# Row loads of a three-layer graph kernel issued by ScalarE, and the last layer's row sums from pair six

## The chip, the cores and the metric

The kernel runs on one core of a Trainium2 chip. The core has TensorE (PE in the profile) for matmuls, VectorE (DVE), ScalarE (ACT), GpSimd (POOL) and SyncE (SP), each with its own in-order stream of instructions; they meet through semaphores. Transfers between HBM and SBUF are started by an instruction of SP, ACT or POOL and carried out by 16 DMA engines. The metric is the device time of one execution in microseconds (us). Before the change it is 1209.71 us, the median of 3 runs (1209.67 to 1210.03).

## The reference

`x` is 4096 x 256 and `adj` is 4096 x 4096, float32. Stripped of its set-up the computation is:

```python
h = jnp.maximum(_layernorm(x, axis=-1), 0.0)
# two graph layers: relu(concat([h, adj @ h]) @ W), with W1 and then W2
x = x + _L0_gnn_ref(h, adj, W1, W2)
h = jnp.maximum(_layernorm(x, axis=-1), 0.0)
# the hypergraph layer
head = (adj > 0).astype(adj.dtype)
head = head / jnp.maximum(jnp.sqrt(jnp.sum(head * head, axis=-1, keepdims=True)), 1e-12)
inc = adj + head
x = x + (inc @ h) / jnp.sum(inc, axis=-1, keepdims=True)
```

So the matrix is multiplied three times, and the last layer also needs, for each of its 4096 rows, the count of its positive entries (for `head`) and the plain sum of the row (for the divisor).

## The kernel before

**Layers, blocks, chunks.** Each of the three products runs over 8 blocks `b` of 512 rows of `adj`, and each block over 16 chunks of 256 of the summed index. A chunk of the transposed matrix is a tile `raw` of 128 x 1024 (512 KB). The code counts blocks through all layers by `q` and chunks by `n` or `c`; the first graph layer is `q` = 0 to 7. In the last layer two chunks go together as a pair `i`, eight pairs to a block (`NP`), 64 in all.

**Two-part precision.** ACT copies each chunk into the short float32r format (`hi`, in `split_chunk` and `split_pair`), DVE forms the remainder (`lo` = raw - hi, in `lo_of`), and PE does three matmuls for each 128 x 512 piece: hi by hi, hi by lo and lo by hi (lines 1088 to 1090, in `three`), 12 to a chunk and 24 to a pair. `hi` has places for three chunks (or pairs), `lo` for two: ACT may split pair `i` once PE is done with pair `i - 3`, DVE once PE is done with pair `i - 2`. DVE further counts positive entries in the first layer (`count_chunk`, line 816), and in the last layer adds the scaled mask to the pairs whose `inc` was not stored in the second layer: `step(i + 2)` and `add(i + 1)` ahead of the split of pair `i` (lines 875 and 880). Pairs 0, 1, 2 and 4 of the last layer's first block come ready made from `inc_mem`; pairs 3, 5, 6 and 7 take both operations.

**Row sums.** For the divisor the matrix is read once more in its natural layout, `adj_rows`: 32 row tiles of four pieces (128 x 1024, 512 KB), 64 pieces "early" in the first layer and 64 "late" in the last. ACT sums each piece by a copy with an accumulator (`sum_early` and `sum_late`, lines 654 and 661), which raises the semaphore `rows_used`. Early pieces use two places (`nat` and `xblk`), late ones four (`rows_late`, `LATE_RING`). `early_at(j)` and `late_at(j)` are the chunk and the pair after whose split ACT sums piece `j`. The early sums stand on average 1.7 chunks apart. The late ones stand after pairs 1 to 48 (two of them for pair 0 are also taken after pair 1), since the loop asks for `late_at(late) <= i and i`.

**Who issues the loads.** SP issues the chunk and pair loads (`load` and `load_pair`, lines 334 and 372; the next chunk five chunks ahead, the next pair six pairs ahead, once DVE has split what lay there) and, between them, the row loads (`load_early_rows`, line 380, and `load_late_rows`, line 389). A row load waits until the sum that used its place last is done. The first four late loads stand behind pair 4's load and wait for the end of the second layer, as pair 4's load itself does.

**Start of the last layer.** Between its first pairs the kernel also finishes the second layer: DVE takes the last block's result (`take_x`, line 909, at pair 0), PE transposes it after pair 1 (`turn_x`, line 1158), DVE takes its statistics after splitting pair 2 (`ln_stats`, line 757), ACT the root at pair 3 and the normalized values at pair 4 (`norm_x`, `g_hi_of_x`), and DVE their remainder after pair 5.

Of the kernel before, what the change touches and what calls it, by code (L numbers as in the profile page):

```python
# [12 lines left out]
CW = CT * BW  # L13
NC = N // (P * CT)
CHUNKS = NB * NC
# [36 lines left out]
EARLY_TILES = ROW_TILES // 2  # L52
PARTS = 4
PIECES = EARLY_TILES * PARTS
# [7 lines left out]
def early_at(j):  # L62

    return NC + 1 + (107 * j) // (PIECES - 1)


def late_at(j):

    return (49 * j) // PIECES


def gnn_kernel(nc, adj_t, adj_rows, x_rows, x_cols, w, out, h_mem, x1_mem, rn_mem, rd_mem, inc_mem):
# [3 lines left out]
    with ExitStack() as ctx:  # L76
# [249 lines left out]
        def _(sp):  # L326
# [46 lines left out]

            def load_early_rows(j):
                if j == 0:
                    sp.wait_ge(w_lo_ready, 4)
                if j >= 2:
                    sp.wait_ge(rows_used, j - 1)
                tile, part = j // PARTS, j % PARTS
                sp.dma_start(rows_early[j % 2], adj_rows[tile, :, part * CW:(part + 1) * CW]  # L380
                             ).then_inc(rows_full[j % 2], 16)

            def load_late_rows(j):
                if j < LATE_RING:
                    sp.wait_ge(chunk_done, 2 * CHUNKS)
                else:
                    sp.wait_ge(rows_used, PIECES + j - LATE_RING + 1)
                tile, part = EARLY_TILES + j // PARTS, j % PARTS
                sp.dma_start(rows_late[:, j % LATE_RING, :], adj_rows[tile, :, part * CW:(part + 1) * CW]
                             ).then_inc(late_full[j % LATE_RING], 16)  # L390

            def store_head(b):
# [13 lines left out]

            early = late = 0
            for n in range(NC, 2 * CHUNKS):
                load(n)
                while early < PIECES and early_at(early) + 1 <= n:  # L410
                    load_early_rows(early)
                    early += 1
            for i in range(4):
                load_pair(i)
            for i in range(4, NB * NP):
                load_pair(i)
                while late < PIECES and (late < LATE_RING or late_at(late - LATE_RING) + 6 <= i):
                    load_late_rows(late)
                    late += 1
            for k in range(K):  # L420
# [127 lines left out]
        def _(act):  # L548
# [97 lines left out]
            def norm_sqrt(number):  # L646
                act.wait_ge(cols_step, 6 * number + 1)
                group = NORM_GROUPS[number]
                nc.scalar.activation(col_b[:, group], col_a[:, group], ACT.Sqrt).then_inc(norm_root, 1)

            def sum_early(j):
                tile, part = j // PARTS, j % PARTS
                act.wait_ge(rows_full[j % 2], 16 * (j // 2 + 1))
                nc.scalar.activation(rows_early[j % 2], rows_early[j % 2], ACT.Copy,  # L654
                                     accum_out=early_sums[:, tile, part:part + 1]).then_inc(rows_used, 1)
# [48 lines left out]

            early = late = 0
            for q in range(1, 2 * NB):
                for c in range(NC):
# [6 lines left out]
                    while early < PIECES and early_at(early) <= n:  # L714
                        sum_early(early)
                        early += 1
                    if (q, c) == (5, 5):
                        norm_sqrt(0)
# [8 lines left out]
            for i in range(NB * NP):  # L727
                split_pair(i)
                if i == LAST_ROOT:
                    ln_root(NB + LN_HEAD, IT)  # L730
                if i == LAST_NORM:
                    for part in range(2):
                        norm_x(2 * NB, part)
                    g_hi_of_x(2 * NB)
                while late < PIECES and late_at(late) <= i and i:
                    sum_late(late)
                    late += 1
                if i == 3 * NP + 4:
                    take_row(4, row_late)
# [548 lines left out]
```

## Time and profile before

| what | value |
|---|---|
| median of 3 runs | 1209.71 us |
| the profiled execution: its time, and its span in the trace | 1206.91 us, 1205.1 us |
| PE busy, of the span | 1161.6 us (96%) |
| DVE busy | 991.4 us (82%) |
| ACT busy | 626.1 us (52%) |
| DMA, mean over the span | 302 GB/s |

The profile is of one execution. Its slices show PE busy in nine tenths or more of nearly all of the span, and DVE at seven to nine tenths. A matmul's recorded length (0.39 us) overlaps the next one's; PE starts one every 0.227 us, so that a chunk is 2.72 us of PE and a pair 5.45 us. What can be won is therefore read from the places where PE has a gap, and from what ended each gap; the other engines' idle time matters only where it leads to one.

### The profile page before, as it was taken

The numbers are of one execution on the slowest core, as the hardware profiler recorded it, in microseconds if no ns is written. First come the engines' busy times: TensorE is split into PE (matmuls) and PEld (weight loads), VectorE is DVE, ScalarE is ACT, GpSimd is POOL, SyncE is SP. The second block draws the span as 40 slices with busy tenths as digits, with TensorE's granted clock in tenths as the row PEclk, the third lists the DMA queues.
The fourth block names the chain that finished last, engine by engine and source line by source line (L and its number), as shares of the span: only waits on it lengthen the run. The fifth ranks groups of instructions, "written<-read, shape, count | busy, mean of one in ns | idle before, by whom it ended". The sixth has DMA issues, their size and how long they took to land.

```text
span 1205.1 us, 14873 instructions
## 1 busy us (share of the span) xinstructions
PE 1161.6 (96%) x5349; PEld 965.7 (80%) x5349; DVE 991.4 (82%) x917; ACT 626.1 (52%) x827; POOL 59.6 (5%) x112
## 2 busy tenths in 40 slices
PE   4999999999999999999999999999799999999997
PEld 3887878787787878888888888888678888888886
DVE  6977878668787777889888889887898888989886
ACT  5555555555565543345544544545666665655331
POOL 1000000000000000010000000000000000000000
PEclk9999999999999999999999999999999999999999
DMA  9778878888788967898999999999999999998631
GB/s 359 237 242 296 308 283 314 299 315 285 290 306 298 335 239 267 286 328 295 322 332 310 319 313 315 331 306 359 395 356 330 360 365 337 362 371 294 224 135 61
DMA packets 102120, 363.83 MB, mean 302 GB/s; under 512 B 11232, under 2 KB 11296, under 8 KB 102048
## 3 DMA queue, kind: packets, MB, share of 16 engines
q1 hardware_dynamic: 88400, 314.09, 72.7%
q0 software_dynamic: 13648, 48.80, 11.5%
q8 instruction: 43, 0.70, 0.2%
q14 instruction: 29, 0.24, 0.1%
HBM read 305.14 MB, written 57.70 MB: 301 GB/s over the span
## 4 chain that ended last, share of the span: by engine, by line
PE 88%; DVE 6%; ACT 2%; issue 2%; DMA 1%; SPq 0%; DVEq 0%; ACTq 0%
PE main L1088 28%; PE main L1090 28%; PE main L1089 28%; DVE lo L749 2%; DVE acc L816 1%; PE made L1090 1%; DMA rows_late<-adj_rows 1%; PE made L1088 1%; ACT hi L668 1%; PE made L1089 1%; DVE stats L757 1%; DVE lo_last L749 1%; ACT g_hi L560 1%; PE made L1158 1%; ACT x_all L566 0%
## 5 line engine op out<-in xcount | busy, mean ns | idle before, releaser
L1090 PE MATMUL main<-lo,g_hi 128*128 128x512 f32 x1280 | 498.9, 390 | 0.0
L1088 PE MATMUL main<-hi,g_hi 128*128 128x512 f32 x1200 | 470.3, 392 | 12.2 <-DVE lo L749 12.2
L1089 PE MATMUL main<-hi,g_lo 128*128 128x512 f32 x1200 | 467.1, 389 | 0.0
L668 ACT ACTIVATE hi<-raw 128x1024 fp32r<-128x1024 f32 x256 | 270.3, 1060 | 301.1 <-PE main L1090 249.0
L749 DVE TENSOR_TENSOR lo<-raw,hi 128x1024 fp32r<-128x1024 f32 x256 | 312.7, 1221 | 89.5 <-PE main L1090 86.7
L1090 PEld LDWEIGHTS main<-lo,g_hi 128*128 128x128 f32 x1280 | 240.6, 188 | 50.8
L1088 PEld LDWEIGHTS main<-hi,g_hi 128*128 128x128 f32 x1200 | 225.3, 188 | 62.4 <-ACT hi L668 14.5
L1089 PEld LDWEIGHTS main<-hi,g_lo 128*128 128x128 f32 x1200 | 225.4, 188 | 45.2
L816 DVE SCALAR_TENSOR_TENSOR acc<-raw,acc 128x1024 f32<-128x1024 f32 x120 | 146.0, 1217 | 0.7
L1088 PE MATMUL main<-hi_last,g_hi 128*128 128x512 f32 x336 | 132.1, 393 | 9.9 <-DVE lo_last L749 5.1
L1089 PE MATMUL main<-hi_last,g_lo 128*128 128x512 f32 x336 | 131.3, 391 | 0.0
L1090 PE MATMUL main<-lo_last,g_hi 128*128 128x512 f32 x256 | 99.6, 389 | 0.0
L1088 PEld LDWEIGHTS main<-hi_last,g_hi 128*128 128x128 f32 x336 | 63.5, 189 | 24.8 <-issue 11.6
L661 ACT ACTIVATE rows_late<-rows_late 128x1024 f32<-128x1024 f32 x64 | 66.9, 1046 | 13.7 <-DMA rows_late<-adj_rows 13.3
L1089 PEld LDWEIGHTS main<-hi_last,g_lo 128*128 128x128 f32 x336 | 63.5, 189 | 13.1
L749 DVE TENSOR_TENSOR g_lo<-made,g_hi 128x1024 fp32r<-128x1024 f32 x12 | 14.7, 1223 | 53.4 <-ACT g_hi L560 53.4
L682 ACT ACTIVATE hi_last<-raw_last 128x2048 fp32r<-128x2048 f32 x20 | 38.3, 1916 | 35.5 <-PE main L1090 30.7
L1090 PEld LDWEIGHTS main<-lo_last,g_hi 128*128 128x128 f32 x256 | 48.1, 188 | 10.0
L862 DVE TENSOR_TENSOR made<-raw,made 128x1024 f32<-128x1024 f32 x46 | 56.0, 1217 | 0.0
L855 DVE SCALAR_TENSOR_TENSOR made<-raw,rn_row 128x1024 f32<-128x1024 f32 x41 | 49.9, 1217 | 0.0
L441 POOL DMA_DIRECT2D h_old<-h_mem x32 | 17.1, 536 | 484.2 <-PE main L1090 347.6
L654 ACT ACTIVATE nat<-nat 128x1024 f32<-128x1024 f32 x32 | 33.5, 1048 | 3.6 <-DMA nat<-adj_rows 3.6
(144 smaller groups left out, 1098.4 us busy)
## 6 DMA issues: line engine op xcount, KB each, us to landing
raw<-adj_t SPq DMA_DIRECT2D x280, 512.0 KB, 5.8
rows_late<-adj_rows SPq DMA_DIRECT2D x64, 512.0 KB, 8.0
inc_mem<-made SPq DMA_DIRECT2D x46, 512.0 KB, 6.6
h_old<-h_mem POOLq DMA_DIRECT2D x32, 512.0 KB, 6.6
nat<-adj_rows SPq DMA_DIRECT2D x32, 512.0 KB, 6.0
xblk<-adj_rows SPq DMA_DIRECT2D x32, 512.0 KB, 5.6
raw_first<-inc_mem SPq DMA_DIRECT2D x22, 512.0 KB, 5.8
raw_first<-adj_t SPq DMA_DIRECT2D x22, 512.0 KB, 5.8
```

Source lines behind the costliest of these rows:

```text
L441: pool.dma_start(h_old[:, :, :].bitcast(f32), h_mem[layer_of(q), q % NB, k, :, :, :]).then_inc(h_loaded, 16)
L654: nc.scalar.activation(rows_early[j % 2], rows_early[j % 2], ACT.Copy, accum_out=early_sums[:, tile, part:part + 1]).then_inc(rows_used, 1)
L661: nc.scalar.activation(rows, rows, ACT.Copy, accum_out=late_sums[:, tile, part:part + 1]).then_inc(rows_used, 1)
L668: nc.scalar.activation(hi_at(n), raw_at(n), ACT.Copy).then_inc(hi_ready, 1)
L682: nc.scalar.activation(hi_pair(i), pair_at(i), ACT.Copy).then_inc(hi_ready, 2)
L749: return nc.vector.tensor_tensor(dest, value, high.bitcast(f32), ALU.subtract)
L816: ins = nc.vector.scalar_tensor_tensor(out=acc[:, :], in0=raw_at(n), scalar=0.0, in1=acc[:, :], op0=ALU.is_gt, op1=ALU.add)
L855: nc.vector.scalar_tensor_tensor(out=wide(made_place[place]), in0=wide(raw_at(n)), scalar=0.0, in1=scale_of(q), op0=ALU.is_gt, op1=ALU.mul ...
L862: nc.vector.tensor_tensor(place, raw_at(n), place, ALU.add).then_inc(made_ready, 1)
L1088: nc.tensor.matmul(dest, stationary[HI], moving[HI], start=start, stop=False)
L1089: nc.tensor.matmul(dest, stationary[LO], moving[HI], start=False, stop=False)
L1090: return nc.tensor.matmul(dest, stationary[HI], moving[LO], start=False, stop=stop)
```

## The change

The early and late row loads leave SP's stream for ACT's. Early loads 0 and 1 stand ahead of the first layer's second block, and load `j + 2` stands right behind sum `j`; late loads 0 to 3 stand behind the split of pair 2, and load `j + 4` right behind sum `j`. Each waits for the sum that frees its place, which for every load but the first ones is the sum just ahead of it in the same stream. The late sums begin after pair 5, the sixth pair, instead of pair 1, and their spacing is 45/64 instead of 49/64 of a pair, so that the last comes after pair 49 instead of pair 48.

```diff
 def late_at(j):
-    return (49 * j) // PIECES
+    return (45 * j) // PIECES
...
@@ block.sync
-            def load_early_rows(j):
...
-            def load_late_rows(j):
...
-                while early < PIECES and early_at(early) + 1 <= n:
-                    load_early_rows(early)
-                    early += 1
...
-                while late < PIECES and (late < LATE_RING or late_at(late - LATE_RING) + 6 <= i):
-                    load_late_rows(late)
-                    late += 1
...
@@ block.scalar
+            def load_early_rows(j):
+                if j >= 2:
+                    act.wait_ge(rows_used, j - 1)
+                else:
+                    act.wait_ge(w_lo_ready, 4)
+                tile, part = j // PARTS, j % PARTS
+                act.dma_start(rows_early[j % 2], adj_rows[tile, :, part * CW:(part + 1) * CW]
+                              ).then_inc(rows_full[j % 2], 16)
+
+            def load_late_rows(j):
+                if j < LATE_RING:
+                    act.wait_ge(chunk_done, 2 * CHUNKS)
+                else:
+                    act.wait_ge(rows_used, PIECES + j - LATE_RING + 1)
+                tile, part = EARLY_TILES + j // PARTS, j % PARTS
+                act.dma_start(rows_late[:, j % LATE_RING, :], adj_rows[tile, :, part * CW:(part + 1) * CW]
+                              ).then_inc(late_full[j % LATE_RING], 16)
...
             early = late = 0
+            for j in range(2):
+                load_early_rows(j)
...
                         sum_early(early)
                         early += 1
+                        if early + 1 < PIECES:
+                            load_early_rows(early + 1)
...
                 split_pair(i)
+                if i == 2:
+                    for j in range(LATE_RING):
+                        load_late_rows(j)
...
-                while late < PIECES and late_at(late) <= i and i:
+                while late < PIECES and late_at(late) + 5 <= i:
                     sum_late(late)
                     late += 1
+                    if late + LATE_RING <= PIECES:
+                        load_late_rows(late + LATE_RING - 1)
```

ACT's stream at the start of the last layer before the change, from the split of pair 1 (`hi_last<-raw_first`) to that of pair 4; the rows with `late_sums` are the row sums:

```order
L682 ACTIVATE hi_last<-raw_first 128x2048 [waits chunk_done,pair_full1]
L661 ACTIVATE rows_late,late_sums<-rows_late 128x1024 [waits late_full0]
L661 ACTIVATE rows_late,late_sums<-rows_late 128x1024 [waits late_full1]
L661 ACTIVATE rows_late,late_sums<-rows_late 128x1024 [waits late_full2]
L682 ACTIVATE hi_last<-raw 128x2048 [waits chunk_done,pair_full2]
L661 ACTIVATE rows_late,late_sums<-rows_late 128x1024 [waits late_full3]
L682 ACTIVATE hi<-raw 128x2048 [waits chunk_done,inc_ready]
L557 ACTIVATE root<-var 128x4 [waits var_ready]
L661 ACTIVATE rows_late,late_sums<-rows_late 128x1024 [waits late_full0]
L661 ACTIVATE rows_late,late_sums<-rows_late 128x1024 [waits late_full1]
L682 ACTIVATE hi_last<-raw_last 128x2048 [waits chunk_done,pair_full4]
```

Here ACT splits pair 2 only after three sums, each of which waits for its own load.

The same stretch of ACT's stream in the changed kernel:

```order
L675 ACTIVATE hi_last<-raw_first 128x2048 [waits chunk_done,pair_full1]
L675 ACTIVATE hi_last<-raw 128x2048 [waits chunk_done,pair_full2]
L641 DMA rows_late<-adj_rows 128x1024 [waits chunk_done] x4
L675 ACTIVATE hi<-raw 128x2048 [waits chunk_done,inc_ready]
L532 ACTIVATE root<-var 128x4 [waits var_ready]
L675 ACTIVATE hi_last<-raw_last 128x2048 [waits chunk_done,pair_full4]
```

The split of pair 2 follows that of pair 1 directly, and the four first row loads stand behind it.

ACT's stream in the first layer before the change, at the second block's chunks 1 to 3, with the result's copy `h_new` and two early sums:

```order
L668 ACTIVATE hi<-raw 128x1024 [waits chunk_done,raw_full2]
L589 ACTIVATE h_new<-main 128x1024 [waits chunk_done]
L654 ACTIVATE nat,early_sums<-nat 128x1024 [waits rows_full0]
L668 ACTIVATE hi<-raw 128x1024 [waits chunk_done,raw_full3]
L654 ACTIVATE xblk,early_sums<-xblk 128x1024 [waits rows_full1]
L668 ACTIVATE hi<-raw 128x1024 [waits chunk_done,raw_full4]
```

Here nothing but the sums stands between the splits.

The same stretch in the changed kernel:

```order
L661 ACTIVATE hi<-raw 128x1024 [waits chunk_done,raw_full2]
L564 ACTIVATE h_new<-main 128x1024 [waits chunk_done]
L647 ACTIVATE nat,early_sums<-nat 128x1024 [waits rows_full0]
L632 DMA nat<-adj_rows 128x1024 [waits rows_used]
L661 ACTIVATE hi<-raw 128x1024 [waits chunk_done,raw_full3]
L647 ACTIVATE xblk,early_sums<-xblk 128x1024 [waits rows_full1]
L632 DMA xblk<-adj_rows 128x1024 [waits rows_used]
L661 ACTIVATE hi<-raw 128x1024 [waits chunk_done,raw_full4]
```

Behind each sum stands a load that waits for that sum to be complete, and the next split stands behind the load.

## Rows read from the trace of the kernel before

**Rows 1.** Waits of PE, whole run: who waited for whom; us, times, longest us.

```profile
PE main L1088 <- DVE lo L749: 17.0, 10, 3.1
PE main L1088 <- DVE lo_last L749: 5.1, 3, 2.3
```

**Rows 2.** Timeline of PE: start us, us, engine, line, operation [idle before, releaser].

```profile
846.20 0.47 PE L1088 MATMUL main<-hi_last,g_hi 128*128 128x512 f32 x1 [1.72 <-DVE lo_last L749]
851.77 1.04 PE L1158 MATMUL made<-ident,xblk 128*128 128x128 f32 x8
855.95 0.76 PE L1088 MATMUL main<-hi_last,g_hi 128*128 128x512 f32 x1 [3.15 <-DVE lo L749]
...
876.99 0.47 PE L1088 MATMUL main<-hi_last,g_hi 128*128 128x512 f32 x1 [1.14 <-DVE lo_last L749]
...
1184.56 0.47 PE L1088 MATMUL main<-hi_last,g_hi 128*128 128x512 f32 x1 [2.27 <-DVE lo_last L749]
```

**Rows 3.** Chain of work that ended last, start of the last layer.

```profile
840.93 9.48 DMA rows_late<-adj_rows
```

**Rows 4.** Timeline of ACT, start of the last layer.

```profile
839.16 1.92 ACT L682 ACTIVATE hi_last<-raw_first 128x2048 fp32r<-128x2048 f32 x1 [1.74 <-PE main L1090]
846.68 1.06 ACT L661 ACTIVATE rows_late<-rows_late 128x1024 f32<-128x1024 f32 x1 [5.60 <-DMA rows_late<-adj_rows]
...
851.49 1.90 ACT L682 ACTIVATE hi_last<-raw 128x2048 fp32r<-128x2048 f32 x1
```

**Rows 5.** Timeline of DVE, start of the last layer.

```profile
845.98 2.28 DVE L880 TENSOR_TENSOR raw<-raw,step 128x2048 f32<-128x2048 f32 x1
853.51 2.29 DVE L749 TENSOR_TENSOR lo<-raw,hi_last 128x2048 fp32r<-128x2048 f32 x1 [5.25 <-ACT hi_last L682]
855.72 1.42 DVE L757 BATCH_NORM_STATS2 stats<-made 128x6 f32<-128x256 f32 x4
...
859.94 2.28 DVE L749 TENSOR_TENSOR lo_last<-raw,hi 128x2048 fp32r<-128x2048 f32 x1
...
867.73 2.28 DVE L749 TENSOR_TENSOR lo<-raw_last,hi_last 128x2048 fp32r<-128x2048 f32 x1
...
874.55 2.28 DVE L749 TENSOR_TENSOR lo_last<-raw_last,hi_last 128x2048 fp32r<-128x2048 f32 x1
```

**Rows 6.** Stretches: stretch, its length, busy us of each engine, granted clock, DMA share, GB/s.

```profile
855.00:858.00 3.00, 2.05 (x5) 1.69 (x6) 2.93 (x12) 1.43 (x2) 0.00 (x0) 0.62 1.03 412
```

**Rows 7.** Timeline of SP, start of the last layer.

```profile
839.98 1.88 SPq L389 DMA_DIRECT2D rows_late<-adj_rows  x4
```

**Rows 8.** Issues of row loads by line: ns of one, least, median and most.

```profile
L389 SPq DMA_DIRECT2D rows_late<-adj_rows x64: 328/430/996, 840.0 to 1094.6; - x64
L380 SPq DMA_DIRECT2D xblk<-adj_rows x32: 327/423/1606, 92.0 to 434.4; - x32
```

**Rows 9.** Timeline of ACT, first layer, second block.

```profile
98.36 1.05 ACT L654 ACTIVATE nat<-nat 128x1024 f32<-128x1024 f32 x1
99.31 0.19 ACT L654 ACTIVATION_READ_ACCUMULATOR nat<-nat 128x1 f32 x1
99.40 1.05 ACT L668 ACTIVATE hi<-raw 128x1024 fp32r<-128x1024 f32 x1
...
114.46 1.06 ACT L668 ACTIVATE hi<-raw 128x1024 fp32r<-128x1024 f32 x1 [1.87 <-PE main L1090]
```

**Rows 10.** Timeline of DVE, first layer, second block.

```profile
101.20 1.22 DVE L749 TENSOR_TENSOR lo<-raw,hi 128x1024 fp32r<-128x1024 f32 x1
...
106.88 1.22 DVE L816 SCALAR_TENSOR_TENSOR acc<-raw,acc 128x1024 f32<-128x1024 f32 x1
```

**Rows 11.** Timeline of SP, first layer, second block.

```profile
93.89 3.08 SPq L334 DMA_DIRECT2D raw<-adj_t  x2
```

**Rows 12.** Chunk loads of the first layer (90 to 440 us).

```profile
DMA to landing us min/median/max: 3.4/5.3/9.0
```

**Rows 13.** Timeline of ACT, middle of the last layer, behind two sums.

```profile
1019.06 1.92 ACT L682 ACTIVATE hi<-raw 128x2048 fp32r<-128x2048 f32 x1 [1.44 <-PE main L1090]
```

More of the change, by code:

```diff
@@ L372, in load_pair @@
                     sp.dma_start(pair_at(i)[:, s, :], source).then_inc(pair_full[i % PAIR_RING], 16)
-            def load_early_rows(j):
[L375 to L381, printed above, removed]
-            def load_late_rows(j):
[L384 to L390, printed above, removed]
             def store_head(b):
@@ L405, in _ @@
                 load(n)
-            early = late = 0
             for n in range(NC, 2 * CHUNKS):
                 load(n)
-                while early < PIECES and early_at(early) + 1 <= n:
-                    load_early_rows(early)
-                    early += 1
             for i in range(4):
```

## The prediction

> **What bounds the kernel now.** I read the shares first, then who PE waited for, then the chain of waits, and only then the timelines around PE's gaps. PE is busy for 96% of the span, so there is little to win, and it lies in named places. PE's waits on the main products come to 22.1 us, all of them for DVE's remainder `lo` [rows 1]. Most of the first line are seven or eight alike gaps of the first layer; at the start of the last layer stand four gaps, of which 1.72, 3.15 and 1.14 us are shown [rows 2] (the fourth lies between the last two). The chain of waits runs there through a row load of 9.48 us [rows 3], which makes the start of the last layer the stage that this change touches.
>
> The reader should see this there. ACT finishes splitting pair 1 at 839.16 + 1.92 = 841.08, then stands 5.60 us for the first row load, sums three pieces, and splits pair 2 only at 851.49 [rows 4]. DVE, done with pair 3's addition at about 848.2 (it starts at 845.98, and the next operation of such a run can start 2.2 us later), stands 5.25 us for that split [rows 5]. PE stands 3.15 us for DVE in turn [rows 2], and after it its granted clock has a mean of 0.62 over 855 to 858 [rows 6]: part of that stretch runs at the lower of the two levels, 1.2 instead of 2.4 GHz. From 855.72 on DVE works without a stop until pair 5 is split at 874.55 + 2.28 = 876.83; PE starts pair 5 at 876.99 [rows 2, 5]. So what counts until then is when DVE's unbroken run begins.
>
> **The start of the last layer.** The three sums and their wait go from between the splits of pairs 1 and 2. The split of pair 2 then stands right behind that of pair 1, 841.1 to 843.0, earlier than DVE wants it. DVE's `lo` of pair 2 follows pair 3's addition at 848.2 and ends at 850.5, so its wait of 5.25 us goes. What is late next is PE: DVE's statistics need the transposes of the second layer's last result, which stand behind pair 1 on PE and end at 851.77 + 1.04 = 852.81 [rows 2]. DVE waits for them from 850.5, a new wait of some 2.3 us, and starts the statistics at 852.8 instead of 855.72. The shift is 2.9 us, not 5.25. Behind it the run of DVE is the same (its operations depend on pair loads and splits that lie earlier by as much or more), so `lo` of pair 3 ends at 859.94 + 2.28 - 2.9 = 859.3, of pair 4 at 867.1, of pair 5 at 873.9 [rows 5].
>
> PE by these times: pair 2 starts without a gap at 852.7 and ends at 858.1 (5.45 us a pair at full clock); gaps of about 1.2 us before pair 3, 2.3 before pair 4, 1.3 before pair 5, which starts at 874.1 instead of 876.99. The gaps after pair 1 thus still sum to about 4.8 us; the gain is that PE reaches pair 5 2.9 us earlier. The lower clock behind the 3.15 us gap goes with that gap, but it brings nothing more, because DVE, not PE, sets pair 5's start. A gap of 2.27 us at 1184.56 has a first matmul of 0.47 us, as the gaps of 1.72 and 1.14 us have, where the one behind 3.15 us takes 0.76 [rows 2]; if the new 2.3 us gap did bring the low level, the next gap would take up 1.3 us of it.
>
> **The four first loads.** SP spent 1.88 us on them between the loads of pairs 4 and 5 [rows 7]; pairs 5 to 7 are now issued up to that much earlier. ACT spends about as much after 843.0, up to 844.9, and its next split, of pair 3, cannot start before that pair's addition ends at 848.2 [rows 5]. Its cost is nothing; if the issues took as long as the longest row, 4 x 1.6 us, ACT would be free at 849.4, and `lo` of pair 3 would still be 7 us away. The first sum now stands behind the split of pair 5, which itself waits for an addition behind pair 3's remainder (859.3): at least 14 us after the issue, for a load that took 9.48 us [rows 3].
>
> **Sixty-odd waits and issues on each of two stretches of ACT.** No row shows a load issued by ACT. The nearest are SP's issues of the same transfers: 0.33 us at least, a median of 0.42 to 0.43, 1.61 at most [rows 8]. The wait for the sum just ahead also takes away the overlap with the next operation: a sum starts at 98.36, its accumulator is read by 99.31 + 0.19 = 99.50, and the split starts at 99.40 [rows 9], so 0.10 us. I take w = 0.43 + 0.10 = 0.53 us for each load, with bounds of 0 (it lies in a wait that ACT has anyway; a gain is excluded, as ACT only gets more to do) and 1.71.
>
> In the first layer the tightest place I find is the sum behind `h_new`. The next split ends at 100.45 there, and DVE starts its remainder at 101.20, held by its own work [rows 9, 10]. That covers 0.75 us; w of 0.53 fits. Such a sum stands in five blocks. The gaps of 1.7 us in this layer begin with a split for which ACT stood 1.87 us on PE [rows 9], so a load ahead of it is hidden too. In the last layer, behind two sums, ACT stood 1.44 us on PE [rows 13]; two loads take 1.06. A split there may even be late: PE lets it go one pair, 5.45 us, before it lets DVE go, and it lasts 1.92. So these cost nothing at w = 0.53. Moving the last sum from pair 48 to 49 leaves one whole pair to the degrees that follow pair 50. What SP no longer waits for in the first layer brings nothing: no gap of PE there is ended by a transfer.
>
> The sum is -2.9 us. The profiled execution took 1206.91 us, with 1.81 us around its span of 1205.1, so it would take 1204.0. The median shown stands 2.80 us above that execution; with the same distance the median after is 1209.71 - 2.9 = **1206.8 us**.
>
> **Row loads in a queue of their own.** In rows, a chunk load of the first layer lands 3.4 to 9.0 us after its issue [rows 12]; the second load of the pair issued from 93.89 is out by 96.97 and first read at 106.88, 9.9 us later [rows 10, 11]. If a row load shared the engines with it that would have stood behind it, the longer of both would end later by one load, 0.524 MB at 412 GB/s [rows 6], 1.3 us: only the slowest landings, 9.0 + 1.3, then pass 9.9, by 0.4 us. The Trainium skill (DMA: Bandwidth & Descriptors, section Queues, rings and completion order) states that SP and ACT each own a row of rings on the same 16 engines and that an engine goes round between rows with work; the mixing in this paragraph is what follows by it. No row of this trace shows it.
>
> **Rivals.**
> - *The gain shrinks.* The first row loads and pairs 4 to 7 all fall between 839 and 846 us, about 6 MB with the store of the last block. At 412 GB/s [rows 6] that is some 15 us, until about 854, and pair 5's mask step is due behind the statistics, near 855. Mixed with row loads, pair 5 could come 0.5 to 2 us late, on DVE's unbroken run; or the first layer's sums cost some 0.2 us in each of five blocks. For it speaks that the engines are full there, against it that pair 5 is issued earlier than before. The median would be 1207.4 to 1209.5, about 1208.2 us.
> - *Slower: ACT becomes the bound of the last layer.* Its place is pairs 5 to 49, its price w. There ACT does per pair one split, 1.92 us, and 64/45 = 1.42 sums of 1.14 us, each with a load: 1.92 + 1.42 x (1.14 + w) passes 5.45 us from w = 1.34 on. At w = 1.6 it is 5.81, 0.36 us over, and 45 pairs make 16 us; less about 3.5 us that the split's lead covers and the 2.9 won, the median would be 1219 us. Just above the point it is a few us, 1210 to 1213. For it speaks only the longest issue [rows 8], against it the median.
> - *More is won.* If pairs 5 to 7, issued earlier, or the freed ACT let DVE's run pass more quickly, up to the 1.3 us gap before pair 5 would go too: 1205.5 us. Against it: DVE's run has no idle time left in it to win.
>
> **How the numbers follow.** The forecast has 0.57, the smaller gain 0.24, the slower case 0.12 and the larger gain 0.07. The forecast's own range is 1206.2 to 1207.4. The range that should hold 8 in 10 leaves out most of the slower case and the extremes of the others: 1205.6 to 1210.4. A change of 0.2%, 2.4 us, is about what a measurement of this kernel can tell from none. Faster than 1207.3 are nearly all of the forecast (0.51) and the larger gain (0.07), together 0.58; within it the rest of the forecast, the smaller gain and the mildest slower cases, 0.30; slower 0.12.
>
> **What would show it.** Right: no wait of ACT for a row load at the start of the last layer; the split of pair 2 directly behind pair 1's; DVE's long wait there for PE's transposes, about 2.3 us, in place of 5.25 for ACT; no stretch of low clock; PE at pair 5 near 874. Unchanged gaps of about 1.7 us in the first layer's blocks. Wrong: issues on ACT above 1 us, new gaps of PE at the blocks' second and third chunks, DVE waiting for a pair load between 853 and 875, or PE idle in the middle of the last layer behind a late split.

## The result and the profile after

| | before | after |
|---|---|---|
| median, us | 1209.12 (1206.83 to 1211.12, 20 runs) | 1205.50 (1203.82 to 1209.38, 20 runs) |
| ratio | 1 | 0.9976, interval 0.9967 to 0.9985 |
| profiled execution, us | 1206.91 | 1207.84 |
| its span, us | 1205.1 | 1206.0 |

The changed kernel is faster by 0.24% (0.15 to 0.33%), which is 2.9 us of 1209.12 (1.8 to 4.0). The two medians lie 3.6 us apart, a quotient of 0.9970; the ratio comes from all runs of both kernels, and its interval holds that too. The profiled execution is nevertheless 0.9 us longer than that of before. So the two traces can't be compared by their spans; each stage has to be compared from its own start. First the page of after: the span, the engines, and the two queues that SP and ACT issue into.

```profile
span 1206.0 us, 14873 instructions
PE 1165.0 (97%) x5349; PEld 968.5 (80%) x5349; DVE 991.6 (82%) x917; ACT 628.1 (52%) x827; POOL 59.6 (5%) x112
...
q1 hardware_dynamic: 69968, 246.97, 57.8%
q10 hardware_dynamic: 18432, 67.12, 15.2%
```

The row loads now go through a queue of their own, q10. Before, q1 carried it all, 72.7% of the engines' time; now it is 57.8 and 15.2. The number of instructions is unchanged.

Timeline of PE, start of the last layer and the gap near its end, to be held against [rows 2]:

```profile
848.26 0.47 PE L1090 MATMUL main<-hi_last,g_hi 128*128 128x512 f32 x1 [1.52 <-DVE lo_last L751]
853.80 1.04 PE L1160 MATMUL made<-ident,xblk 128*128 128x128 f32 x8
854.59 0.47 PE L1090 MATMUL main<-hi_last,g_hi 128*128 128x512 f32 x1
861.52 0.47 PE L1090 MATMUL main<-hi,g_hi 128*128 128x512 f32 x1 [1.21 <-DVE lo_last L751]
869.31 0.47 PE L1090 MATMUL main<-hi_last,g_hi 128*128 128x512 f32 x1 [2.06 <-DVE lo L751]
...
876.52 0.39 PE L1090 MATMUL main<-hi_last,g_hi 128*128 128x512 f32 x1
...
1183.89 0.47 PE L1090 MATMUL main<-hi_last,g_hi 128*128 128x512 f32 x1 [2.26 <-DVE lo_last L751]
```

PE was done with pair 0 at 848.26 - 1.52 = 846.74, and before at 846.20 - 1.72 = 844.48. This execution thus comes 2.26 us later into the last layer; all but about 0.1 us of that it lost in the first layer, below. With 2.26 taken off, every step can be compared. Pair 2 follows the transposes without a gap (it had 3.15 us), the gaps ahead of pairs 3 and 4 are 1.21 and 2.06, and the last gap ends at 1183.89 - 2.26 = 1181.63, where it ended at 1184.56: 2.9 us earlier. Pair 5 starts at 876.52, with no gap ahead of it.

Timeline of DVE in the same place, against [rows 5]:

```profile
850.23 2.29 DVE L751 TENSOR_TENSOR lo<-raw,hi_last 128x2048 fp32r<-128x2048 f32 x1
854.87 1.42 DVE L759 BATCH_NORM_STATS2 stats<-made 128x6 f32<-128x256 f32 x4 [2.35 <-PE made L1160]
...
873.71 2.28 DVE L751 TENSOR_TENSOR lo_last<-raw_last,hi_last 128x2048 fp32r<-128x2048 f32 x1
```

The 5.25 us of waiting for ACT's split are gone, and in their place DVE stands 2.35 us for PE's transposes. The difference of the two, 2.90, is the gain in this stage.

Timeline of ACT, first the start of the last layer, against [rows 4 and 7] (ACTq is ACT's sequencer, which issues transfers), then behind the split of pair 5:

```profile
841.42 1.92 ACT L675 ACTIVATE hi_last<-raw_first 128x2048 fp32r<-128x2048 f32 x1 [1.74 <-PE main L1092]
841.55 2.02 ACTq L641 DMA_DIRECT2D rows_late<-adj_rows  x4
843.24 1.90 ACT L675 ACTIVATE hi_last<-raw 128x2048 fp32r<-128x2048 f32 x1
...
867.10 1.04 ACT L654 ACTIVATE rows_late<-rows_late 128x1024 f32<-128x1024 f32 x1
...
868.26 0.34 ACTq L641 DMA_DIRECT2D rows_late<-adj_rows  x1
868.64 1.06 ACT L654 ACTIVATE rows_late<-rows_late 128x1024 f32<-128x1024 f32 x1 [0.41 <-ACT rows_late L654]
```

The split of pair 2 stands right behind that of pair 1. The four loads stand behind that split in the program, and yet they are issued from 841.55 on, while the split of pair 1 is still running and that of pair 2 has not begun: the sequencer is ahead of the engine, and issues loads whose wait is already met while the engine works. Where a load waits for the sum just ahead, ACT itself stands still, as before 868.64. In the first layer the sum behind `h_new` shows the same [rows 9 for before]:

```profile
98.56 1.05 ACT L647 ACTIVATE nat<-nat 128x1024 f32<-128x1024 f32 x1
...
99.73 0.33 ACTq L632 DMA_DIRECT2D nat<-adj_rows  x1
100.16 1.06 ACT L661 ACTIVATE hi<-raw 128x1024 fp32r<-128x1024 f32 x1 [0.47 <-ACT nat L647]
```

From the sum's start to the next operation's it is 1.60 us, and was 1.04 [rows 9]. A load behind a sum costs ACT 0.56 us here.

Issues by line, ns of one (least, median, most):

```profile
L641 ACTq DMA_DIRECT2D rows_late<-adj_rows x64: 334/334/677, 841.5 to 1092.1; - x64
L632 ACTq DMA_DIRECT2D nat<-adj_rows x32: 334/334/378, 89.5 to 424.0; - x32
```

An issue on ACT takes 0.334 us (median). On SP [rows 8] shows medians of 0.42 and 0.43, but only for two of the three destinations; the loads into `nat` have 0.342 before the change:

```profile
L380 SPq DMA_DIRECT2D nat<-adj_rows x32: 327/342/1358, 89.3 to 429.8; - x32
```

And the four first loads, issued in a row, take ACT a median of 0.444 us each. So these rows don't show that ACT issues faster than SP. Then stretches of the last layer, with the columns of [rows 6]; the first is the one that had the low clock before:

```profile
855.00:858.00 3.00, 3.00 (x15) 2.45 (x14) 2.93 (x11) 1.05 (x2) 0.00 (x0) 1.00 1.02 416
870.00:874.00 4.00, 4.00 (x13) 3.07 (x12) 3.87 (x3) 2.55 (x2) 0.00 (x0) 0.57 0.90 296
...
1184.00:1186.00 2.00, 2.00 (x6) 1.57 (x7) 2.00 (x2) 0.00 (x0) 0.00 (x0) 0.57 0.06 18
1186.00:1189.00 3.00, 3.00 (x12) 2.36 (x11) 2.14 (x1) 1.91 (x1) 0.00 (x0) 0.72 0.00 0
```

The low level of the clock has left 855 to 858. It now stands behind the gaps of 2.06 and 2.26 us, in parts of 870 to 874 and of 1184 to 1189.

This also tells why the profiled execution of after is the longer one. Up to 1183.89 it is 0.67 us ahead of before (1184.56), which is 2.26 us lost in the first layer less 2.93 won. Its end is 0.9 us behind (1206.0 against 1205.1), so some 1.6 us go after the last gap, where the clock is low in this execution and was not in that of before.

What it lost in the first layer lies in the sixth block. Timeline of ACT there, then of PE, then the stretch behind the gap:

```profile
314.09 1.06 ACT L647 ACTIVATE nat<-nat 128x1024 f32<-128x1024 f32 x1 [1.62 <-DMA nat<-adj_rows]
319.74 1.06 ACT L647 ACTIVATE xblk<-xblk 128x1024 f32<-128x1024 f32 x1 [1.92 <-DMA xblk<-adj_rows]
```

```profile
327.00 0.47 PE L1090 MATMUL main<-hi,g_hi 128*128 128x512 f32 x1 [2.25 <-DVE lo L751]
```

```profile
329.00:333.00 4.00, 4.00 (x15) 3.16 (x14) 2.64 (x4) 1.06 (x1) 0.00 (x0) 0.76 0.86 324
```

ACT stood for two row loads, so its sums and the work behind them were late; PE's gap is 2.25 us instead of about 1.7, and the low clock follows it, a mean of 0.76 over 329 to 333. Whether this belongs to the change or to this one execution is what two of the experiments ask.

### The profile page after: what moved, and what is told of

Same layout as the page of the kernel before. It is cut to its first block, busy times and chain, and to the rows that moved or that the text cites. A ratio compares the mean times of both kernels' runs of the same rounds, so it can differ in the third digit from the quotient of the medians.

```text
span 1206.0 us, 14873 instructions
## 1 busy us (share of the span) xinstructions
PE 1165.0 (97%) x5349; PEld 968.5 (80%) x5349; DVE 991.6 (82%) x917; ACT 628.1 (52%) x827; POOL 59.6 (5%) x112
## 3 DMA queue, kind: packets, MB, share of 16 engines
q1 hardware_dynamic: 69968, 246.97, 57.8%
q10 hardware_dynamic: 18432, 67.12, 15.2%
## 4 chain that ended last, share of the span: by engine, by line
PE 88%; DVE 6%; ACT 3%; issue 2%; DMA 1%; ACTq 0%; DVEq 0%
PE main L1090 28%; PE main L1092 28%; PE main L1091 28%; DVE lo L751 1%; DVE acc L818 1%; ACT hi L661 1%; DMA xblk<-adj_rows 1%; DVE stats L759 1%; DVE lo_last L751 1%; PE made L1092 1%; PE made L1090 1%; PE made L1091 1%; ACT g_hi L535 1%; PE made L1160 1%; ACT x_all L541 0%
## 5 line engine op out<-in xcount | busy, mean ns | idle before, releaser
L1092 PEld LDWEIGHTS main<-lo_last,g_hi 128*128 128x128 f32 x256 | 48.3, 189 | 10.1
```

The source lines that it names most:

```text
L1092: return nc.tensor.matmul(dest, stationary[HI], moving[LO], start=False, stop=stop)
```

## The experiments

Each run was compared with runs of the kernel before on the same chip. Theory A, the prediction's: the whole gain is the later start of the last layer's sums, and which engine issues the loads is worth nothing by itself. Theory B: the gain comes from SP, which no longer carries the row loads. Theory C says that ACT's loads in the first layer brought the lateness in its sixth block. Theory D says that this lateness is the chance of one execution; theory E, that pair 5's load lands late beside the row loads, hidden by DVE's new wait; theory F, that the pair loads alone make it late.

**The later start alone, loads left on SP.** On the kernel before:

```
-    return (49 * j) // PIECES
+    return 5 + (45 * j) // PIECES
```

> Both row loads stay on SP; only the late sums begin after pair 5 and stand 45/64 of a pair apart. Theory A (the gain is the split of pair 2 that no longer stands behind three sums): DVE's wait of 5.25 us for that split goes, DVE waits some 2.3 us for PE's transposes, and the time is 2.9 us below the kernel before, ratio about 0.9976, as in the change. Theory B (the gain is that SP no longer carries the row loads, so that pairs come sooner): at most 0.5 us is won, ratio 0.9995 to 1.0.

Measured: 1206.01 us (1203.72 to 1209.24, 12 runs), ratio 0.9976 (0.9965 to 0.9987), the ratio of the whole change. Timeline of PE, then of DVE, then the line of ACT's waits for the rows (us, times, longest):

```profile
859.14 0.47 PE L1088 MATMUL main<-hi,g_hi 128*128 128x512 f32 x1 [1.21 <-DVE lo_last L749]
866.93 0.47 PE L1088 MATMUL main<-hi_last,g_hi 128*128 128x512 f32 x1 [2.07 <-DVE lo L749]
873.76 0.47 PE L1088 MATMUL main<-hi_last,g_hi 128*128 128x512 f32 x1 [1.11 <-DVE lo_last L749]
```

```profile
852.49 1.43 DVE L757 BATCH_NORM_STATS2 stats<-made 128x6 f32<-128x256 f32 x4 [2.38 <-PE made L1158]
```

```profile
ACT rows_late L661 <- DMA rows_late<-adj_rows: 41.3, 18, 5.6
```

The wait of 2.38 us, the three gaps and pair 5's start at 873.76 are what the prediction named (2.3; 1.2, 2.3 and 1.3; 874.1). One line of code makes all of the gain, and theory B falls. ACT stands 41.3 us for row loads in this profile, and it costs nothing that can be measured: ACT has the time to spare.

**The loads on ACT, the sums where they were.** On the changed kernel:

```
-    return (45 * j) // PIECES
+    return (49 * j) // PIECES
...
-                if i == 2:
+                if i == 0:
                     for j in range(LATE_RING):
...
-                while late < PIECES and late_at(late) + 5 <= i:
+                while late < PIECES and late_at(late) <= i and i:
```

> Both row loads on ACT, but the late sums begin after pair 1 and stand 49/64 of a pair apart as before; the first four late loads stand behind the split of pair 0. Theory A: ACT still waits some 5 us for the first row load between the splits of pairs 1 and 2, DVE waits about 5 us for pair 2's split, and the time is that of the kernel before within 0.5 us, ratio 0.9995 to 1.0005, or up to 1.5 us above it if the loads on ACT cost something in the first layer. Theory B: 2 us or more below.

Measured: 1210.16 us (1209.34 to 1213.79, 11 runs), ratio 1.0011 (1.0002 to 1.0020). Timelines of DVE, PE and ACT:

```profile
854.83 2.29 DVE L751 TENSOR_TENSOR lo<-raw,hi_last 128x2048 fp32r<-128x2048 f32 x1 [6.68 <-ACT hi_last L675]
```

```profile
857.27 0.76 PE L1090 MATMUL main<-hi_last,g_hi 128*128 128x512 f32 x1 [4.59 <-DVE lo L751]
```

```profile
841.59 1.92 ACT L675 ACTIVATE hi_last<-raw_first 128x2048 fp32r<-128x2048 f32 x1 [4.39 <-PE main L1092]
...
851.15 1.06 ACT L654 ACTIVATE rows_late<-rows_late 128x1024 f32<-128x1024 f32 x1 [1.81 <-DMA rows_late<-adj_rows]
...
852.79 1.91 ACT L675 ACTIVATE hi_last<-raw 128x2048 fp32r<-128x2048 f32 x1 [0.49 <-ACT rows_late L654]
```

DVE's wait returns and is longer than before, 6.68 against 5.25: `lo` of pair 2 starts 1.3 us later than in [rows 5], and the kernel is 0.11% slower (1.3 us of 1209.35). Each of the three sums that stand ahead of that split now has a load behind it, but the first two of these loads fall into waits for the next rows. The third sum starts 0.7 us later than before (851.15 against 850.43), since its rows land later; from its start to the split it is 1.64 us where it was 1.06, which is the load behind it. Here the four first loads also stand ahead of pair 1's split and hold it back until 841.59 (before 839.16 [rows 4]), though DVE waits only 0.23 us for that. So the loads on ACT are not free in themselves; they are free where they stand behind a split that DVE doesn't wait for.

**The first layer's loads back on SP**, the rest as changed; and **the changed kernel a second time**, beside it.

```
+            def load_early_rows(j):      # among SP's loads, behind the same waits as before
...
-            for j in range(2):           # ACT
-                load_early_rows(j)
...
-                        if early + 1 < PIECES:
-                            load_early_rows(early + 1)
```

> The changed kernel with the early row loads given back to SP; the late ones stay on ACT. Theory C (the loads on ACT in the first layer let row loads land late in its sixth block, which widened a gap of PE from 1.66 to 2.25 us and brought a stretch of low clock in the profile of the changed kernel): gaps of 1.66 us in all seven blocks, no low clock in the first layer, and 0.5 to 2 us less than the changed kernel, ratio to before 0.9960 to 0.9972. Theory D (that gap is a chance of one execution and stands in either kernel's runs): as the changed kernel, 0.9976 within 0.0005.

> The changed kernel once more, for a second profile and beside the other three. Theory C: the gap of the sixth block stands again above 2 us; theory D: it is 1.66 us like the others. Both: DVE waits about 2.3 us for the transposes, no wait of ACT for a late row load at the start of the last layer, ratio 0.9967 to 0.9985.

Measured: with the first layer's loads on SP 1205.21 us (1203.80 to 1207.98, 7 runs), ratio 0.9970 (0.9959 to 0.9980); the changed kernel again 1205.25 (1203.88 to 1206.54, 6 runs), ratio 0.9968 (0.9957 to 0.9979). In the profile with these loads on SP all seven gaps are 1.66 to 1.76 us. The second profile of the changed kernel has the sixth block's gap at its old size:

```profile
327.57 0.47 PE L1090 MATMUL main<-hi,g_hi 128*128 128x512 f32 x1 [1.66 <-DVE lo L751]
```

Both ratios lie in the range that theory C had named for the loads on SP, but the two versions do not differ, which is what theory D says. The gap is 1.66 us also in five further profiles of kernels with these loads on ACT: that of the run just above, and, below, those with three more transfers, with the later statistics, and with the first loads later, without and with them. So ACT's loads in the first layer cost nothing that these runs can tell, and the 2.25 us gap is one profile's out of seven. ACT stands for the same two row loads in the second profile too, 0.49 and 1.82 us instead of 1.62 and 1.92, without harm to PE. Why they came later in the first one, and whether that could also happen with the loads on SP, is not settled.

**Three more small transfers behind each load** of the last layer from the fifth on, 16 bytes each, so that w grows and its bytes don't. The rest of the computation is complete.

```
+                    for e in range(3):
+                        act.dma_start(late_rest[e:e + 1, at:at + 4], adj_rows[...]).then_inc(extra_full, 16)
```

> The changed kernel with three tiny extra transfers (16 bytes each) issued by ACT behind each late load from the fifth on, which lengthens w, ACT's cost of a load, by 3 x 0.33 = 1.0 us and moves next to no data. Theory of the prediction (ACT bounds the last layer only from w = 1.34 us on): w goes from about 0.6 to 1.6 us, 0.3 us over per pair, some 5 to 10 us more than the changed kernel, ratio to before 1.000 to 1.006, with gaps of PE behind late splits. If an issue on ACT lies beside the engine's other work instead of in its line, the time is that of the changed kernel, 0.997.

Measured: 1208.58 us (1207.55 to 1211.21, 11 runs), ratio 1.0000 (0.9991 to 1.0009): the gain is eaten up. Timeline of ACT, then of PE, in the middle of the layer:

```profile
1009.20 0.18 ACT L660 ACTIVATION_READ_ACCUMULATOR rows_late<-rows_late 128x1 f32 x1
1009.41 0.36 ACTq L642 DMA_DIRECT2D rows_late<-adj_rows  x1
1009.80 0.91 ACTq L647 DMA_DIRECT2D late_rest<-adj_rows  x3
1010.83 1.92 ACT L681 ACTIVATE hi_last<-raw_first 128x2048 fp32r<-128x2048 f32 x1 [1.45 <-issue]
```

```profile
1045.42 0.47 PE L1097 MATMUL main<-hi,g_hi 128*128 128x512 f32 x1 [0.47 <-DVE lo L758]
1052.22 0.47 PE L1097 MATMUL main<-hi_last,g_hi 128*128 128x512 f32 x1 [1.08 <-DVE lo_last L758]
```

ACT now stands 1.45 us behind a sum, and PE gets gaps in the middle of the layer, where the changed kernel has none. This is the mechanism of the slower rival. Its formula at 1.45 gives 1.92 + 1.42 x 2.59 = 5.60 us a pair, 0.15 over PE's 5.45, in 45 pairs 6.7, less 3.5 of lead 3.2 us. From PE's start on pair 1 to the last gap's end it is 338.5 us here and 335.5 in the second profile of the changed kernel, 3.0 more; the ratios give 2.9 (3.9 against 0.9968). The expectation, with w at 1.6, was 5 to 10 us and thus too high. One point above the bound doesn't prove the formula, whose lead of 3.5 was an estimate, but its size is right, and the change, which stops ACT for 0.41 to 0.47 us by the same measure, lies far below.

**DVE's statistics one pair later**, on the changed kernel, so that DVE no longer stands for the transposes:

```
-LAST_TURN, LAST_STATS, LAST_ROOT, LAST_RSTD, LAST_NORM, LAST_SPLIT = 1, 2, 3, 3, 4, 5
+LAST_TURN, LAST_STATS, LAST_ROOT, LAST_RSTD, LAST_NORM, LAST_SPLIT = 1, 3, 4, 4, 5, 6
```

> The changed kernel with the statistics of the second layer's last block taken one pair later (after pair 3; the root and the reciprocal at pair 4, the normalized values at pair 5, the remainder at pair 6). Theory A (DVE's unbroken run sets pair 5's start, and its new wait of 2.35 us for PE's transposes is what is left of the old one): the wait goes, pair 5 starts 2.3 us earlier, ratio to before 0.9950 to 0.9960, about 2.3 us below the changed kernel. Rival E (the pair loads that were issued beside the row loads are next): DVE's mask step of pair 5 waits for its load instead, and less than 1 us is won over the changed kernel.

Measured: 1206.53 us (1205.16 to 1207.57, 11 runs), ratio 0.9976 (0.9967 to 0.9985): nothing more is won. Timelines of DVE and PE:

```profile
854.95 2.29 DVE L877 SCALAR_TENSOR_TENSOR step<-raw_last,rn_row 128x2048 f32<-128x2048 f32 x1 [3.53 <-DMA raw_last<-adj_t]
```

```profile
868.43 0.47 PE L1090 MATMUL main<-hi_last,g_hi 128*128 128x512 f32 x1 [3.15 <-DVE lo L751]
```

The wait for the transposes is gone and one of 3.53 us for pair 5's load stands in its place. That is the mechanism of the rival with the smaller gain. In the changed kernel the load is as late: it is issued from 842.22 on and lands up to 13.2 us after its issue, between 855 and 856, and the mask step that needs it starts at 856.89. What covers it there is the 2.35 us in which DVE stands for PE together with the 2.0 us of statistics behind them, which this edit moves away too.

**The four first loads two pairs later**, with the statistics later (first) and without (second):

```
-                if i == 2:
+                if i == 4:
                     for j in range(LATE_RING):
```

> The run with the statistics one pair later, and with the four first late loads behind the split of pair 4 instead of pair 2. Theory E (in that run DVE's mask step of pair 5 waited 3.53 us for its pair load because the four row loads were in flight with it): the wait is gone or under 1 us, pair 5 of the last layer starts some 2.3 us earlier than in the changed kernel, ratio to before 0.9950 to 0.9960. Theory F (pair 5's load is late because the loads of pairs 4 to 6 alone fill the engines): the wait stays at 3 us or more and the ratio at 0.9976.

> The changed kernel with only the four first late loads moved behind the split of pair 4. Both theories: DVE still waits 2.35 us for the transposes and pair 5's load has that long to come in, so the time is that of the changed kernel, ratio 0.9968 to 0.9976; if the first sum then waits for its load, up to 0.5 us more.

Measured: with both edits 1203.65 us (1202.44 to 1205.07, 5 runs), ratio 0.9956 (0.9944 to 0.9968); with the loads alone 1205.75 (1203.58 to 1209.23, 12 runs), ratio 0.9976 (0.9965 to 0.9987). DVE and PE with both edits:

```profile
850.91 2.28 DVE L877 SCALAR_TENSOR_TENSOR step<-raw_last,rn_row 128x2048 f32<-128x2048 f32 x1
```

```profile
872.17 0.66 PE L1090 MATMUL main<-hi_last,g_hi 128*128 128x512 f32 x1 [2.07 <-DVE lo_last L751]
```

Pair 5's mask step now starts without a wait, and between its start on pair 1 and the last gap PE has a single gap, of 2.07 us. From PE's start on pair 1 to its start on pair 5 it is 25.4 us, and 27.9 in the second profile of the changed kernel. Neither edit gains anything alone; with both, the ratio is 0.0020 lower, with intervals that just touch (0.0012 against the changed kernel's second set of runs). The wait of 3.53 us is gone with nothing moved but the row loads, and pair 5's load lands at most 9.1 us after its issue instead of 12.7 (9.2 in the profile with the loads alone). Theory E holds: pair 5's load was late because of the four row loads issued beside it. In the profile with the loads alone DVE stands 3.96 us for the transposes, not 2.35, because pair 3's load, issued ahead of all row loads, came 1.2 us late in that execution.

**The first layer's gaps.** The rest of [rows 1] are the gaps of 1.7 us there. In the profile after, DVE waits 54.8 us for ACT's part of the made block's split (`g_hi`), which ACT does at chunk 7 of a block, while DVE asks for it at chunk 5. DVE's part is put at chunk 7 too:

```
-TAKE, MAKE, SPLIT_MADE_HI, SPLIT_MADE = 1, 3, 7, 5
+TAKE, MAKE, SPLIT_MADE_HI, SPLIT_MADE = 1, 3, 7, 7
```

> The changed kernel with DVE's remainder of the made block (g_lo, first layer) taken after chunk 7 of each block instead of after chunk 5. If the gaps of 1.66 us in each block of the first layer come from DVE standing some 6 us for g_hi, as the waits say, all eight go (seven of 1.66 to 1.76 and one of 0.53 us): about 12 us less than the changed kernel, ratio to before 0.986 to 0.988. If DVE's own work is the bound there, the gap only moves to a later chunk: under 3 us less.

> Both edits of the two runs before on the changed kernel. They touch different stages, so the gains add: about 14 us less than the changed kernel, ratio to before 0.984 to 0.987. If the low clock takes part of it back elsewhere, less than the sum.

> All three edits together: the made block's remainder after chunk 7, the statistics one pair later, the four first late loads behind pair 4. If the gains add, some 2 us below the run with the first of these alone: 1189 to 1190.5 us, ratio to before 0.9835 to 0.9850.

The first run has this edit alone, the second the later statistics too, the third the later first loads besides. Measured: 1192.41 us (1192.16 to 1192.65, 4 runs), ratio 0.9862 (0.9848 to 0.9875); 1191.48 (1190.23 to 1193.34, 4 runs), ratio 0.9859 (0.9843 to 0.9874); and 1187.23 (1186.99 to 1189.65, 5 runs), ratio 0.9825 (0.9812 to 0.9838). Waits of DVE (us, times, longest), first of the changed kernel, then with this edit alone; then PE's waits on the main products in the third run:

```profile
DVE g_lo L751 <- ACT g_hi L535: 54.8, 11, 6.4
```

```profile
DVE g_lo L751 <- ACT g_hi L535: 6.8, 4, 3.2
```

```profile
PE main L1090 <- DVE lo_last L751: 5.8, 3, 2.3
```

48 us of this waiting go, and the time falls by 13 us, over four times what the change under study brought; PE's waits for `lo`, 17.0 us in [rows 1], are no longer among those of the third run. The third version beats both kernels, the one before by 21 to 22 us. The later statistics bring nothing on this version either without the later loads: 0.9859, no better than 0.9862; with them it is 0.9825. The later loads without the later statistics were not run on it. Two expectations missed in part: the second run's ratio lies in its range, but the gains don't add, since the statistics alone bring none; and the third run undercuts its 0.9835 to 0.9850. The stage itself gives what was expected: from pair 1's start to the end of the last gap it is 332.9 us in the third run and 335.5 in the first. The first run's profile has a stretch of low clock behind the last gap and the third's has none, which may be the rest; with 4 and 5 runs this is not shown.

## Why the prediction came out as it did

- *What bounds the start of the last layer:* borne out. The sums between two splits made DVE wait. Taking only them away gives the whole ratio, 0.9976; leaving them there, with the loads on ACT, gives 1.0011.
- *What is late next:* borne out. 2.35 us of waiting for the transposes were measured (2.38 with the loads on SP) where 2.3 were worked out, and the shift is 2.9.
- *DVE's unbroken run and PE's gaps:* borne out, with the gap ahead of pair 4 at 2.06, where 2.3 was forecast.
- *"No stretch of low clock":* missed. The profiled execution has one behind the gap ahead of pair 4, a mean of 0.57 over 870 to 874. It cost the stage next to nothing, since the gap ahead of pair 5, 1.11 without it, was taken up by it; the working had said this for the case that it did not expect. What failed is the reading that it rests on, that a gap whose first matmul takes 0.47 us is followed by the full clock. Behind the gap that ends at 869.31 the first matmul takes 0.47 too, and 1.06 us later they are at 0.63. Timeline of PE after:

```profile
870.37 0.63 PE L1091 MATMUL main<-hi_last,g_lo 128*128 128x512 f32 x1
```

  At the last gap, where no later gap takes it up, it cost this execution some 1.6 us. In the second profile of the changed kernel neither gap brought it: there the forecast holds.
- *The four first loads:* free for ACT, as worked out, by another cover than the one named: they are issued from 841.55 on, beside the splits of pairs 1 and 2, and not after them. That they hold up pair 5's load stands in the working only as a rival; here it stayed covered.
- *w:* 0.53 forecast, 0.56 measured; the issue was shorter (0.334 against 0.43, which left out the loads into `nat` with 0.342) and the rest of the stop behind a sum longer. That the sum came out so near is luck in part, as the two errors cancel. In the rival's formula the sum's 1.14 us already contains the lost overlap of 0.10, so what belongs there is the stop alone, 0.41 to 0.47, against the same bound of 1.34. It stays hidden. The Trainium skill (DMA: Bandwidth & Descriptors, section Issuing engines are not separate DMA queues) states that issuing from several engines saves only the issuing engine's own time, usually small beside the transfer. The runs agree: 0.9976 with the loads on SP and 0.9976 with them on ACT.
- *Unchanged gaps in the first layer:* missed in the profiled execution (2.25 in one block), kept in the second profile of the changed kernel and on the whole, 0.9970 against 0.9968.
- *Row loads in a queue of their own:* a chunk's longest landing was put at 9.0 + 1.3 = 10.3 us. It became 11.7 in the first profile, that with the late sixth block, 10.1 in the second and 8.9 to 10.1 in the five others with these loads on ACT that keep the first layer's work; with them on SP it is 8.7 to 9.1 in three profiles. The medians lie between 5.1 and 5.5 in all of them. So 10.3 held as an upper end but for one profile, whose tail was undersized. How much of the rise is the mixing of the queues, and how much the changed moments of the row loads, no run tells apart.
- *The smaller gain:* its mechanism was real, its effect hidden. The text held against it that pair 5 is issued earlier than before. It is issued 1.9 us earlier (842.22 less 2.26, against 841.90 before), but now amid the issues of the four row loads (841.55 to 843.57) and not behind them, and it lands 13.2 us after its issue at most, where it was 11.9 before. What protected the gain was the new wait of 2.35 us with the statistics behind it, as the 3.53 us showed once both were out of the way.
- *The absolute time:* the measured median, 1205.50 us, lies 1.3 below the 1206.8 forecast and 0.1 below the range of 1205.6 to 1210.4. The term that was off is the distance from the profiled execution to the median, 2.80 us, carried over unchanged. The working's 1206.91 - 2.9 = 1204.0 is what executions of the changed kernel take at a granted clock of 1.000 (1203.8 to 1204.2, from their list), and the median after lies only 1.5 us above it. The kernel before itself has a median of 1209.12 over more runs, 2.21 above its profiled execution, where 1209.71 was taken. The shift of 2.9 us doesn't depend on this: 1206.8 / 1209.71 = 0.9976, the ratio as measured.

## What to carry to other kernels

When a wait is removed, follow the waiting engine to the next thing that it needs: here that gave 2.9 us out of a wait of 5.25, and the transfer behind it would have been next. Two waits that cover one another are won only together; if an edit that removes a wait brings nothing, look at what its engine stands for now before giving the edit up. An engine that issues a load behind its own work pays for the stop, and this is free up to a point that can be estimated from its time per step; what the load's bytes hold up is a second question, as pair 5's load showed.

## What the runs showed of the hardware that was not expected

- ACT's sequencer issues transfers while an operation of the engine runs (four issues from 841.55 to 843.57, beside two splits from 841.42 to 845.14, the second of which stands ahead of them in the program). What stands behind such loads waits for their issue: in the run with the sums where they were, pair 1's split stood behind the four and began at 841.59, after 2.62 us of issuing. A wait for the engine's own sum and the issue behind it stop ACT for 0.41 to 0.47 us, 0.56 with the lost overlap.
- An issue's time depends on more than the engine: 0.334 us (median) by ACT behind sums, 0.444 for ACT's four in a row, 0.342 to 0.43 by SP, by destination. Four row loads of 0.5 MB, issued by ACT beside pair 5's load, made it land up to 12.7 to 13.2 us after its issue, where it was 9.1 and 9.2 with the four moved away.
- The low clock follows a gap of PE in some executions and not in others: 2.06 and 2.26 us had it behind them in the profile after, 2.07 did not with the loads on SP, nor did 2.27 before [rows 2]. Over the 13 profiles, of PE's gaps ended by DVE's `lo` from the first layer's second block on, none of up to 1.83 us was followed by it, 10 of the 23 from 2.06 to 2.27 were, and so were all five from 2.79 up. Where it came, seven or eight matmuls started 0.43 us apart instead of 0.227, which is 1.4 to 1.6 us (13 behind the longest gap, 4.59). Executions of one kernel on one chip differ by up to 5.7 us, and the shortest of the changed kernel are those whose mean granted clock is 1.000.
